# Top-2 experts on 2,048 tokens: dense masked products against rows sent to one region per expert

**Profiler page.** The page is one execution under the profiler, slowest core; times in us unless marked ns, Lnnn a source line. Parts: engine busy times, 40 slices in busy tenths (PEclk is TensorE's granted clock), DMA queues, the critical chain, the costliest instruction groups (busy, mean ns, idle before and its releaser), DMA issues.

```text
span 398.5 us, 9031 instructions
## 1 busy us (share of the span) xinstructions
PE 363.5 (91%) x2401; PEld 278.5 (70%) x2401; DVE 329.2 (83%) x1117; ACT 301.0 (76%) x557; POOL 196.9 (49%) x330
## 2 busy tenths in 40 slices
PE   8698889798888979899899999999999999999993
PEld 7465666576666657566668787887878878788881
DVE  4758979787897979789957889898898898888884
ACT  2356776767768676876688888997888888898883
POOL 5567888878888887878600222122122122121213
PEclk9759999999999999999999999999999999999997
DMA  8910111121111111110032000330013200320000
GB/s 241 354 57 2 54 54 53 53 53 53 26 39 41 53 53 53 53 52 3 2 127 89 0 0 3 107 108 26 0 23 114 103 0 0 109 105 28 0 0 27
DMA packets 18919, 23.07 MB, mean 58 GB/s; under 512 B 1192, under 2 KB 15536, under 8 KB 17872
## 3 DMA queue, kind: packets, MB, share of 16 engines
q1 hardware_dynamic: 18896, 22.80, 17.5%
HBM read 21.68 MB, written 1.11 MB: 57 GB/s over the span
## 4 chain that ended last, share of the span: by engine, by line
PE 50%; DVE 4%; ACT 3%; issue 2%; POOL 0%; DVEq 0%; ACTq 0%; POOLq 0%
PE bank L1229 21%; PE bank L1217 20%; PE bank L1015 5%; PE bank L1137 2%; DVE squares L609 1%; ACT probs L917 1%; PE bank L1107 1%; DVE h_lo L805 1%; PE bank L1085 1%; DVE z L682 1%; DVE h_hi_rest L800 1%; DVE band L830 0%; ACT z L978 0%; ACT L962 0%; ACT squares L926 0%
## 5 line engine op out<-in xcount | busy, mean ns | idle before, releaser
L460 POOL TENSOR_SCALAR w<-z,z_max 128x256 f32<-128x256 f32 x256 | 133.7, 535 | 41.2 <-issue 29.7
L682 DVE CUSTOM_DVE_ANT_0 z<-bank,band 128x256 f32<-128x256 f32 x256 | 95.7, 418 | 26.9 <-issue 20.4
L978 ACT ACTIVATE z<-bank,cols,w_scale 128x512 f32<-128x512 f32 x128 | 99.5, 778 | 23.3 <-PE bank L1217 22.8
L917 ACT ACTIVATE probs<-bank 128x512 f32<-128x512 f32 x128 | 72.8, 595 | 39.3 <-PE bank L1015 38.2
L498 POOL TENSOR_TENSOR band<-band 128x512 f32<-128x512 f32 x24 | 32.8, 1365 | 108.5 <-DVE band L830 108.5
L1015 PE MATMUL bank<-ident,w 128*128 128x128 f32 x512 | 73.7, 287 | 0.6 <-ACT probs L917 0.6
L1015 PEld LDWEIGHTS bank<-ident,w 128*128 128x128 f32 x512 | 56.8, 144 | 19.7 <-issue 14.3
L805 DVE TENSOR_TENSOR h_lo<-z,qk_parts 128x512 fp32r<-128x512 f32 x64 | 43.7, 691 | 19.2 <-ACT qk_parts L985 18.2
L805 DVE TENSOR_TENSOR h_lo<-z,h_hi_rest 128x512 fp32r<-128x512 f32 x64 | 55.9, 907 | 2.1 <-ACT h_hi_rest L985 1.3
L1137 PE MATMUL bank<-probs,v_wide 128*32 128x256 f32 x512 | 35.1, 392 | 18.3 <-ACT probs L917 9.5
L1217 PE MATMUL bank<-stack,w_hi 128*128 128x512 f32 (+1 forms) x128 | 51.7, 404 | 0.1
(11 more groups left out here) (136 smaller groups left out, 606.3 us busy)
## 6 DMA issues: line engine op xcount, KB each, us to landing
probs<-mask_rows SPq DMA_DIRECT2D x8, 1024.0 KB, 4.6
w_raw<-in_w_v_dram SPq DMA_DIRECT2D x16, 256.0 KB, 2.9
band<-in_rel_ext_dram SPq DMA_DIRECT2D x4, 768.0 KB, 8.4
w_t<-in_w_in_hid_dram SPq DMA_DIRECT2D x8, 256.0 KB, 2.7
w_t<-in_w_hid_out_dram SPq DMA_DIRECT2D x8, 256.0 KB, 3.1
x_sb<-in_x_dram SPq DMA_DIRECT2D x1, 896.0 KB, 6.9
out_dram<-x_sb SPq DMA_DIRECT2D x3, 256.0 KB, 2.3
wmod_sb<-in_wmod_dram SPq DMA_DIRECT2D x1, 384.0 KB, 3.5
```

The lines of the kernel that those rows point to most:

```text
L460: sub = pool.tensor_scalar(w[:, h % WR, qt, :], z[:, h % ZR, qt, :], -1.0, z_max[:, h % ZR, qt:qt + 1], ALU.mult, ALU.add)
L682: last = dve.tensor_tensor_reduce(z[:, h % ZR, qt, :], score_bank[h % SB][:, qt * S:(qt + 1) * S], band[:, h, last_key:last_key + S][:, :: ...
L917: act.activation(probs[:, slot, :, :], turned_bank[h % 2][:, :].rearrange("p (k q) -> p k q", k=QT), ACT.Exp, scale=-1.0).then_inc(s_p, 1)
L978: act.activation(hidden[:, t % HR, :], bank[t % 2][:, :], ACT.Silu, bias=cols[:, C_B1 + t:C_B1 + t + 1], scale=w_scale[:, e, t % HC:t % HC ...
```

**Old kernel.**

| | value |
|---|---|
| time, median of 3 | 402.23 us (401.88 to 402.73) |
| profiled execution, its own time | 400.28 us |
| its span | 398.5 us |
| PE (TensorE matmul) busy | 363.5 us, 91% |
| DVE (VectorE) busy | 329.2 us, 83% |
| ACT (ScalarE) busy | 301.0 us, 76% |
| POOL (GpSimd) busy | 196.9 us, 49% |
| mean granted TensorE clock | 0.977 |

**Computes.**

```python
# x: 8 batches x 256 tokens x 128; 16 heads of 8; 8 experts, hidden 512, two experts per token
h = _layernorm(x) * (1 + ca) + sa
x = x + ga * attention(h)                 # 16 heads, relative bias, softmax
h = _layernorm(x) * (1 + cb) + sb
gates = softmax(h @ gw.T + gate_b)
_, top_idx = jax.lax.top_k(gates, 2)
for i in range(8):
    mask = jnp.any(top_idx == i, axis=1)[:, None]
    t = (h * mask) @ W1[i].T + b1[i]      # 128 -> 512, rows of W1 and W2 normalised
    t = t * sigmoid(t)
    out = out + mask * (t @ W2[i].T + b2[i])   # 512 -> 128
return x + gb * out
```

**Modification.**

- The second layer norm, the gating and a running count per expert are done for each batch of 256 tokens, two batches behind attention, inside the head steps of batches 2 to 7 and in two more rounds of 16 steps after the last batch (12 more than before in the first of them).
- For each token and each of its two experts a slot in a DRAM buffer is computed; POOL sends the rows there by four indirect DMAs of 128 rows per batch. The buffer has a region of 2,048 slots per expert, filled beforehand with empty rows. A row also carries its destination in the output.
- 23 tiles of 256 rows are computed in fp32: the first 256 slots of each of the 8 experts, loaded by plain DMAs, and 15 more, whose place is read from a table made from the counts. POOL loads those 15 by an indirect DMA each, and DVE copies the expert's weights to a ring.
- Each tile is turned on PE, goes through 4 + 4 matmuls of 256 columns, is turned back and sent by two indirect DMAs to a DRAM buffer of 4,096 rows. Rows of empty slots carry an index that lies outside and is not written.
- When all tiles are sent, the 4,096 rows are loaded in four groups, two rows per token are added, multiplied by gb and added to x. Three groups are done by DVE and one by POOL.
- The split of the weights in parts, the masks and the masked sums are gone. Of each batch's 16 subtractions w = max - z, three move from POOL to ACT.

The diff, cut to its core:

```diff
...
+    TOKENS = B * S
+    TOP = 2
+    TILE = 2 * P
+    EXTRA = (TOP * TOKENS - E) // TILE
+    SLOTS = E * TOKENS
...
-        w1_lo = sb("w1_lo", [P, E, HID], F32R)
-        w2_hi = sb("w2_hi", [P, E, HC, D], F32R)
-        w2_lo = sb("w2_lo", [P, E, HC, D], F32R)
+        norm_sq = sb("norm_sq", [P, E, HC + 1])
...
+                head_step(B - 1, h, True, True, False, True)
+            for h in range(H):
+                head_step(B, h, False, True, False, True)
+            for h in range(H):
+                head_step(B + 1, h, False, False, False, True)
...
+                pair_step(B + 1, p, False, False, False, True)
...
+                sp.dma_start(slots_dram[:, :, bass.ds(b, 1), :],
+                             empty_row[:, :].unsqueeze(1).unsqueeze(1).to_broadcast([P, E, 1, 2 * ROW])).then_inc(
+                                 s_empty, 16)
...
+            sp.wait_ge(s_sent, 16 * QT * TOP * B)
+            for i in range(E):
+                if i >= RR:
+                    sp.wait_ge(s_x_ps, i - RR + 1)
+                    sp.wait_ge(s_ysent[(i - RR) % YR], 32 * ((i - RR) // YR + 1))
+                sp.dma_start(rows[:, i % RR, :, :].rearrange("p c r -> p (c r)"),
+                             slots_dram[:, i, 0, :]).then_inc(s_rows[i % RR], 16)
+            for i in range(YR):
+                sp.wait_ge(s_ysent[i], 32 * len(range(i, NT, YR)))
+            for g in (GT - 1, *range(GT - 1)):
+                for k in range(TOP):
+                    at = slice(g * GT, (g + 1) * GT)
+                    sp.dma_start(y_all[:, k, at, :], y_in[:, k, at, :]).then_inc(s_yin[g], 16)
+            for n, g in enumerate((0, 1, 2, 3)):
+                if g < GT - 1:
+                    sp.wait_ge(s_fin[0], 3 * (g + 1))
+                else:
+                    sp.wait_ge(s_fin[1], 3)
...
+            def send_rows(c, q):
...
+                pool.indirect_dma_start(h2_slots, bass.IndirectOffsetOnAxis(ap=slot_at[:, q:q + 1], axis=0),
+                                        h2_rows[:, q, :], None).then_inc(s_sent, 16)
...
+            def load_extra(i):
...
+                pool.wait_ge(s_table, TABLE)
+                pool.wait_ge(s_x_ps, i - RR + 1)
+                pool.wait_ge(s_ysent[(i - RR) % YR], 32 * ((i - RR) // YR + 1))
+                pool.indirect_dma_start(rows[:, i % RR, :, :].rearrange("p c r -> p (c r)"), None, pairs_dram,
+                                        bass.IndirectOffsetOnAxis(ap=extra_at[:, i - E:i - E + 1], axis=0)).then_inc(
+                                            s_extra[i % RR], 16)
+            def send_y(i):
+                pool.wait_ge(s_yrow, i + 1)
+                for c in range(2):
+                    to = rows[:, i % RR, c, 0:1].bitcast(U32)
+                    pool.indirect_dma_start(y_dram, bass.IndirectOffsetOnAxis(ap=to, axis=0),
+                                            y_rows[:, i % YR, c, :], None, bounds_check=TOP * TOKENS - 1,
+                                            oob_is_err=False).then_inc(s_ysent[i % YR], 16)
...
+            AHEAD = 3
+            for i in range(NT):
+                if E <= i + AHEAD < NT:
+                    load_extra(i + AHEAD)
+                sem, count = loaded(i)
+                pool.wait_ge(sem, count)
+                send_y(i)
...
+            def choose_best(c):
...
+                dve.tensor_tensor(logits[:, 0, :, :], tail_bank[:, S:S + QT * E].rearrange("p (t e) -> p t e", t=QT),
+                                  gate_b_row[:, :].unsqueeze(1).to_broadcast(wide), ALU.add).then_inc(s_route, 1)
...
+            def number_best(c):
...
+                for t in range(QT):
+                    last = dve.max(top8[:, t, :], logits[:, 2, t, :])
...
+            def mark_best(c):
...
+                dve.wait_ge(s_route_c, ROUTE_C)
+                dve.tensor_tensor(chosen_flat, expert_no[:, :, :], top_no[:, :, :].rearrange(
...
+            def find_slots(c):
+                dve.wait_ge(s_rank, c + 1)
+                dve.tensor_tensor(slot_of[:, :, :, :], chosen[:, :, :, :], front_bank[:, 0:QT * E].rearrange(
+                    "p (t e) -> p t e", t=QT).unsqueeze(2).to_broadcast([P, QT, TOP, E]), ALU.mult).then_inc(s_route, 1)
+                step_done(c, 11)
...
+                at_least(dve, s_sent, 16 * QT * TOP * c)
+                dve.tensor_copy(slot_at[:, :], slot_sum[:, :]).then_inc(s_slot, 1)
...
+            def list_tiles():
...
-                if own and h == 9:
-                    e = bass.ds(b, 1)
-                    dve.wait_ge(s_w1h, b + 1)
-                    dve.tensor_tensor(w1_lo[:, e, :], w1_t[:, :].unsqueeze(1), w1_hi[:, e, :].bitcast(F32),
-                                      ALU.subtract).then_inc(s_w1l, 1)
-                if own and h == 15:
-                    e = bass.ds(b, 1)
-                    dve.wait_ge(s_w2h, b + 1)
...
+            def copy_walls(j):
...
+                at_least(dve, s_yt, E + j - WC + 1 if j >= WC else 0)
+                e = dve.value_load(extra_w[0:1, j:j + 1], min_val=0, max_val=E - 1)
+                dve.tensor_copy(wall_extra[:, j % WC, :].unsqueeze(1), wall[:, bass.ds(e, 1), :]).then_inc(s_wx, 1)
...
+            def take_x(i):
...
+                dve.tensor_copy(x_t[:, i % 2, :], x_bank[:, 0:TILE]).then_inc(s_xt, 1)
+            def take_y(i):
...
+                    dve.wait_ge(s_ysent[i % YR], 32 * (i // YR))
+                dve.tensor_copy(y_rows[:, i % YR, :, :].rearrange("p c d -> p (c d)"),
+                                back_bank[:, 0:TILE]).then_inc(s_yrow, 1)
+            take_x(0)
+            for i in range(NT + 2):
+                if i >= 2:
+                    take_y(i - 2)
+                if i + 1 < NT:
+                    take_x(i + 1)
+                if E <= i + 2 < NT:
+                    copy_walls(i + 2 - E)
+            for g in range(GT - 1):
+                at = slice(g * GT, (g + 1) * GT)
+                gate_wide = gb_wide[:, 2 * g:2 * g + 2, :].unsqueeze(2).to_broadcast([P, 2, QT, D])
+                total = y_all[:, 0, at, :]
+                dve.wait_ge(s_yin[g], 32)
...
+            def subtract(b, h):
...
+                for qt in range(QT):
+                    sub = act.activation(w[:, h % WR, qt, :], z[:, h % ZR, qt, :], ACT.Identity, scale=-1.0,
+                                         bias=z_max[:, h % ZR, qt:qt + 1])
...
+            def finish_y(i):
+                act.wait_ge(s_l2, HC * (i + 1))
+                at_least(act, s_back, i - 1)
+                consts = walls(i)
+                act.activation(y_t[:, i % 2, :], y_bank[i % 2][:, 0:TILE], ACT.Identity,
+                               bias=consts[:, W_B2:W_B2 + 1], scale=consts[:, W_S2:W_S2 + 1]).then_inc(s_yt, 1)
+            act.wait_ge(s_ns, 3)
+            for t in range(HC * (NT + 1)):
+                i, k = t // HC, t % HC
+                if i < NT:
+                    consts = walls(i)
+                    act.wait_ge(s_l1, t + 1)
+                    at_least(act, s_l2, t - HR + 1)
+                    act.activation(hidden[:, t % HR, :], hidden_bank[t % HC][:, 0:TILE], ACT.Silu,
+                                   bias=consts[:, W_B1 + k:W_B1 + k + 1],
+                                   scale=consts[:, W_S1 + k:W_S1 + k + 1]).then_inc(s_silu, 1)
+                if t >= HC and k == LAG:
+                    finish_y(i - 1)
...
+            def rank(c, nxt, b):
...
+                at_least(pe, s_slot, c)
+                pe.matmul(front_bank[:, 0:QT * E], before[:, :], mask[:, :, :].rearrange("p t e -> p (t e)"),
+                          start=True, stop=False)
...
+            def turn_x(i):
...
+                at_least(pe, s_xt, i)
+                for c in range(2):
+                    last = turn(x_bank[:, c * P:(c + 1) * P], rows[:, i % RR, c, AT_H:AT_H + D])
+                last.then_inc(s_x_ps, 1)
...
-                pe.wait_ge(s_hlo, N1 * g + t + 1)
-                hi, lo = h_hi[t % HR], h_lo[:, t % HR, :]
-                for i, (weights, part) in enumerate(((w2_hi, hi), (w2_hi, lo), (w2_lo, hi))):
-                    last = pe.matmul(bank[2 + e % 2][:, :], weights[:, e, k, :], part,
-                                     start=(k == 0 and i == 0), stop=(k == HC - 1 and i == 2))
...
+                    pe.wait_ge(s_xt, i + 1)
+                    if i < E:
+                        pe.wait_ge(s_wall, 32 * E)
+                    else:
+                        pe.wait_ge(s_wx, i - E + 1)
+                at_least(pe, s_silu, t - HC + 1)
+                pe.matmul(hidden_bank[t % HC][:, 0:TILE], walls(i)[:, k * P:(k + 1) * P], x_t[:, i % 2, :],
+                          start=True, stop=True).then_inc(s_l1, 1)
+            def second_product(t):
+                i, k = t // HC, t % HC
+                pe.wait_ge(s_silu, t + 1)
+                if k == 0:
+                    at_least(pe, s_yt, i - 1)
```

(224 more changed lines are left out.)

664 lines of the change are left out of this document (312 added, 352 removed).

**Effect.** New time over old: 1.054, so slower.

The changed kernel takes 423.87 us (median of 4 runs, 422.33 to 425.06) against 402.08 us before: ratio 1.054, 95% interval 1.050 to 1.058, so 21.8 us slower. 382 us had been forecast, with a range of 358 to 408. The profiled execution took 424.65 us, with a span of 422.8 us. PE fell from 91% to 73% busy and the mean clock from 0.977 to 0.875.

What follows compares the result with a forecast made beforehand. TensorE was taken to bound the expert stage, nearly 190 us of matmuls being replaced. Products' start 244 + tiles 93 + late loads 24 + tail 18 = 379 us of span, plus 2 to 4 outside: 382 us, range 358 to 408.

Steps and rivals of the forecast that it cites:

- a sum of four costs: Additions set against cheaper products: routing inside attention 15 us, exposed routing 35 us, late indirect loads 24 us, tail 18 us.
- the products get much cheaper: Expert stage: 0.42 us a product, 4.0 us a tile, 23 tiles in 93 us, replacing nearly 190 us of matmuls.
- the late loads: Extra tiles: 5.9 us each against 4.0, 1.7 us x 15 = 26 us, partly hidden, entered as 24 us.
- three issues and a landing: Each extra tile: issues of 1.2 us on POOL plus a 2.3 us landing make 5.9 us.
- the cost of routing inside attention: Attention loop: about 5 us of DVE work and waits, some 2 given back; 2.5 us in six batches, 15 us.
- The sign of the forecast: Whole kernel: faster, with chance 0.80, against 0.03 for no change and 0.17 for slower.
- the strongest rival: POOL issues take 2.2 us: 15 tiles at about 8.7 us, attention's subtractions held up, near 425 us; slower overall 0.17.
- The exposed routing: After attention: routing of the last two batches no longer hidden, 35 us with PE nearly idle, products starting near 244 us.
- the tail: Kernel end: last sends, 2 MB loaded, sums of up to three 1.4 us steps on POOL, a store: 18 us.

**Why the prediction was wrong.**

The forecast was 382 us by a sum of four costs against a shorter product stage; 423.87 us were measured. Point by point:

- **That the products get much cheaper was right; that their stage came out at the forecast is in part luck.** 23 tiles at 4.0 us plus 24 us for late loads were to take 117 us; they took 118.2 us (281.2 to 399.4), where the dense products took nearly 190 us. But a tile of 256 rows took 4.36 us, eight products at 0.43 us and four turns (transpositions by a matmul) at 0.22 us, so 23 tiles are 100 us and not 93, and 18 us and not 24 are left for the late loads. By the forecast's own figures, 5.9 us against 4.0 us a tile, the late loads were 1.9 us a tile and not the 1.7 us that its sum took.
- **That an extra tile waits for sends, its own issue and the landing was right; how they make up its period was not.** The forecast put three issues and a landing into every tile, 5.9 us. In the trace the chain runs over two tiles: 5.0 us of turns, products and copies, then 5.6 us of two sends and the next load, 10.6 us for two tiles or 5.3 us a tile. One indirect issue keeps POOL for 1.02 us (1.2 was assumed), and a load takes 2.9 us from issue to landing (2.3 assumed). That 5.3 is near 5.9 is partly chance. With the loads issued one tile earlier the kernel took 409.22 us, 14.7 us less. The Trainium skill, DMA: Bandwidth & Descriptors, section Anatomy of one DMA — SWDGE (gpsimd) path, gives 2.0 us plus the bytes over 436 GB/s for a DMA from this engine; for a store of 128 rows of 512 bytes that is an estimated 2.15 us, and the trace has 2.3 us from issue to landing.
- **The step that failed is the cost of routing inside attention: 2.5 us in each of six batches, 15 us, were taken; it is 8.1 us a batch in the loop, 46.3 us in all.** The sum counted the work of DVE, about 5 us added and 2 dropped, as if a batch grew by what an engine has more to do; DVE is in fact busy 4.6 us a batch longer (23.5 against 18.9 us). The main cause of the measured slowdown is that the new steps stand at fixed places in programs that run in order, and too near to what comes before or after them. PE came 2.6 us a batch too early to the turn of the second norm. And it waited 2.4 us (before 1.2 us) at a value product for DVE's attention result, ahead of which DVE had two groups of small gating operations of 1.0 us each. **With nothing but these steps moved one or two head steps later, all work kept, the kernel took 391.56 us, 32.3 us less, and is 2.7% faster than before the change.** DVE's busy time stayed (93.7 us over four batches, 94.0 unmoved), and both waits were gone. The sign of the forecast was lost on this alone. Even so moved, the scores end at 213.3 us against the 209 of the forecast, and a batch has grown by 4.7 us, so the 2.5 us were also too small for the work itself.
- **The two waits are separate.** With three of four sends left out inside attention the wait for the norm fell from 2.6 to 1.1 us, and with idle turns put in its place PE did not wait for the norm at all; the wait behind DVE was 2.4 us both times.
- **A second link was named only for the strongest rival: the sends hold up POOL.** With three of four sends left out inside attention the kernel took 411.51 us (a single run), about 12 us less. The rival, an issue of 2.2 us, gave 425 us and so the right time, but by luck and from a wrong cause: an issue takes 1.02 us and the extra tiles do not run at 8.7 us.
- **The clock was left out of the sum.** After the 2.6 us of idling PE ran at 1.2 GHz: 16 value matmuls took 1.93 instead of 1.07 us, in all an estimated 3.0 us a batch. The Trainium skill, TensorE: Matmul & The Clock Gate, section What's actually happening, has it that the engine is throttled by default and activity releases it; the trace agrees, in that with 14 idle turns put ahead of this stretch it ran at full clock. But then the lower clock came after the wait behind DVE, a batch was only some 0.5 us shorter, and the kernel took 425.75 us, no less than without the turns. The version with moved steps gained its 32 us at a clock that was hardly higher (0.94 and 0.87 by turns in a batch, against 0.89 in most). The low clock makes the waits dearer; it is not what the moved steps gave back.
- **The exposed routing and the tail were sized a little low.** From the last scores to the first product 35 us were taken, 41.1 measured. Ten microseconds of that are two rounds of four sends in series, each round about 5 us with 0.3 us between issues. The tail was taken as 18 us and is 23.4 us.

Account of the 8.1 us of a batch in the loop, by PE. It is busy 4.5 us longer (24.2 against 19.7 us): an estimated 1.5 us are added matmuls (0.31 us for the norm's turns, 0.72 us for the gate and its turns, 0.45 us for the running count, in the run with filled waits, at full clock), which leaves 3.0 us for the lower clock. It is idle 3.6 us longer: 2.6 us in the new wait for the norm and 1.2 us more behind DVE, less 0.2 us in its other waits. Of the 4.7 us a batch that remain when the steps are moved, 3.9 us are busy time, the same 1.5 us and an estimated 2.4 us of lower clock, and 0.8 us are idle time. What would take them away, with DVE's added work and the emptying of 1.2 MB of slots a batch (POOL waits 0.9 us a batch for it) beside the clock, was not tried.

**What to carry to other kernels.**

When a chain of small dependent operations is threaded through programs that run in order, the engines' busy time says little about its cost: work out for each link when its input is ready against when the engine gets there, since an early arrival stops all that is queued behind it, and small operations put ahead of a result delay whoever needs that result. Try the places of the waits before giving up such a change; here they were worth 32 us, more than the whole slowdown of 21.8 us. The same holds for prefetch distance (how far ahead a load is issued): write the chain from the last use of a buffer over the issue to the landing, and set the distance in tiles by it (one more tile gave 14.7 us).

**What the runs showed of the hardware.**

Elementwise operations of DVE and POOL beside each other slow DVE down. In the tail the first sums of DVE run while POOL does its own group; the timeline after shows the same two operations alone a few lines on:

```profile
412.08 1.59 POOL L619 TENSOR_TENSOR x_sb<-x_sb,probs 128x512 f32<-128x512 f32 x1
```
```profile
411.30 1.25 DVE L1008 TENSOR_TENSOR probs<-probs 128x512 f32<-128x512 f32 x1 [10.60 <-DMA probs<-y_dram]
412.65 1.57 DVE L1012 TENSOR_TENSOR probs<-probs,gb_wide 128x512 f32<-128x512 f32 x1
...
414.86 0.69 DVE L1008 TENSOR_TENSOR probs<-probs 128x512 f32<-128x512 f32 x1
415.65 0.69 DVE L1012 TENSOR_TENSOR probs<-probs,gb_wide 128x512 f32<-128x512 f32 x1
```

1.25 and 1.57 us became 0.69 us each, with equal shapes, once POOL had finished. So the group that was given to POOL (three operations of 1.3 to 1.6 us) cost DVE 1.4 us of the help. POOL can lose too: its third operation took 1.59 us here and 1.26 us in the version with moved steps.

Also unexpected was how small an idle time goes with the lower clock: 2.6 us of waiting were followed by some 6 us at 1.2 GHz, in a stretch that was otherwise nearly full. The length of the wait alone does not settle it: in the same batch 2.40 us of waiting at 141.03 us were followed by full clock (value matmuls in 1.07 us), while with three of four sends left out a wait of 2.40 us at the same place was followed by the lower clock (1.94 us).
